# A megakernel of two mixing layers and a mixture of experts: front loop written out, first expert product computed transposed, row weights applied to the results

### What does this kernel compute?

```
def relu2(x):
    return jnp.square(jax.nn.relu(x))
...
x = hidden_states.reshape(-1, H)                       # 2048 tokens, H = 512
... scores, top 8 of 32 experts, weights cw (T, E)
x_lat = x @ fc1_w.T                                    # LAT = 256
h = relu2(jnp.einsum('tl,eil->eti', x_lat, w1))        # INTER = 256
h = h * cw.T[:, :, None]
y_lat = jnp.einsum('eti,eli->tl', h, w2)
routed = y_lat @ fc2_w.T
shared = relu2(x @ shared_up_w.T) @ shared_down_w.T
return (shared + routed).reshape(orig_shape)
...
x = x + _attn(_cond(x, f, f, ...), ...)
x = x + _ffn(_cond2(x, f, f, ...), ...)
```

### Which lines change?

The `Fori` loops of the front become Python loops, with some work moved: TensorE multiplies `ones` by `ones` before the first mean, before the first variance and before the first products (`turn`); VectorE's product of the last quarter of batch 0 moves ahead of a normalisation's multiplications; `center` of the second norm, the sigmoids of the new rows and their stores change places. In the expert stage ScalarE copies both `w1` of a round to one of two fixed buffers (`own_w1`); `m1` takes these as the stationary operand, so that the hidden rows come out transposed, and `t2`, its eviction and its buffers go. ScalarE squares after the relu (`hidden`); VectorE multiplies the rows of the second product by the routing weights while emptying the bank (`result`). VectorE's and ScalarE's expert loops are written out; TensorE's, GpSimd's and the DMA queue's stay as they were.

```diff
-        HB = place(2, 2, INTER)
-        HTB = place(2, 2, KI, P)
+        HTB = place(4, 2, KI, P)
...
+        W1C = (place(2, KL * INTER), DOWNT)
...
-            def m1(i, q, h, e):
+            def m1(i, q, h):
                 pe.wait_ge(S['xT_copied'], i + 1)
-                if not (isinstance(i, int) and i < 2):
-                    pe.wait_ge(S['h_relu'], i - 1)
+                pe.wait_ge(S['w1_copied'], i + 1)
+                if not (isinstance(i, int) and i < 4):
+                    pe.wait_ge(S['h_relu'], i - 3)
                 for c in range(2):
-                    for k in range(KL):
-                        ins = pe.matmul(bank(2 + q % 2)[:, c * INTER:(c + 1) * INTER], XTB[:, q % 2, c, k],
-                                        W1[:, bass.ds(e[c], 1), k].rearrange("p o i -> p (o i)"),
-                                        start=(k == 0), stop=(k == KL - 1))
+                    w = W1C[q % 2][:, c].rearrange("p (k i) -> p k i", k=KL)
+                    for m in range(KI):
+                        for k in range(KL):
+                            ins = pe.matmul(bank(2 + q)[:, (c * KI + m) * P:(c * KI + m + 1) * P],
+                                            w[:, k, m * P:(m + 1) * P], XTB[:, q % 2, c, k],
+                                            start=(k == 0), stop=(k == KL - 1))
                 ins.then_inc(S['m1_mm'], 1)
...
-            def t2(i, q, h):
+            def m2(i, q, h, e):
                 pe.wait_ge(S['h_ready'], i + 1)
-                if not (isinstance(i, int) and i < 2):
-                    pe.wait_ge(S['hT_copied'], i - 1)
-                for c in range(2):
-                    for k in range(KI):
-                        ins = pe.transpose(bank(4 + q % 2)[:, (c * KI + k) * P:(c * KI + k + 1) * P],
-                                           HB[:, q % 2, c, k * P:(k + 1) * P], IDENT)
-                ins.then_inc(S['t2_mm'], 1)
...
                     if not (last and q > 2):
-                        at(m1, 1, known[q + 1])
-                    at(t2, 0)
+                        at(m1, 1)
                     if not (first and q == 0):
-                        at(m2, -1, known[q - 1])
+                        at(m2, -1, known)
...
+            def own_w1(i):
+                if i >= 2:
+                    act.wait_ge(S['m1_mm'], i - 1)
+                for c, e in enumerate(experts(i, mybir.EngineType.Activation)):
+                    ins = act.activation(W1C[i % 2][:, c], W1[:, bass.ds(e, 1)].rearrange("p o k i -> p (o k i)"), ACT.Copy)
+                ins.then_inc(S['w1_copied'], 1)
+
+            def hidden(i):
+                h = HTB[:, i % 4].rearrange("p c k s -> p (c k s)")
                 act.wait_ge(S['m1_mm'], i + 1)
...
+                if i >= 4:
+                    act.wait_ge(S['m2_mm'], i - 3)
+                act.activation(h, bank(2 + i % 4), ACT.Relu).then_inc(S['h_relu'], 1)
+                act.wait_ge(S['h_relu'], i + 1)
+                act.activation(h, h, ACT.Square).then_inc(S['h_ready'], 1)
...
+            own_w1(0)
+            own_w1(1)
+            for i in range(NP):
+                hidden(i)
+                if i + 2 < NP:
+                    own_w1(i + 2)
...
-            def hidden(i, q, h):
-
-                dve.wait_ge(S['h_relu'], i + 1)
+            def result(i):
                 dve.wait_ge(S['meta_ready'], i + 1)
...
+                dve.wait_ge(S['m2_mm'], i + 1)
+                if i >= 4:
+                    for c in range(2):
+                        dve.wait_ge(y_added[(2 * i + c) % RING], 16 * ((2 * i - 8 + c) // RING + 1))
+                w = WS[:, 2 * i:2 * i + 2].rearrange("p (c o) -> p c o", o=1).to_broadcast([P, 2, LAT])
+                dve.tensor_tensor(YO[:, i % 4], bank(6 + i % 2).rearrange("p (c d) -> p c d", c=2), w, ALU.mult)                   .then_inc(S['y_copied'], 1)
...
+            for i in range(NP):
+                if i + 2 < NP:
+                    xT(i + 2)
+                    meta(i + 2)
+                if i >= 1:
+                    result(i - 1)
+            result(NP - 1)
...
-            with pool.Fori(1, B - 1) as b:
-                slots(body_items(b), body_items(b + 1)[0], b, USUAL, True)
+            for b in range(1, B - 1):
+                slots(body_items(b), body_items(b + 1)[0] if b + 1 < B - 1 else last_items[0], b, USUAL, True)
...
             center(1, 1)
-            normalise(1, 1)
-            product(0, 3)
+            normalise(1, 1, lambda: product(0, 3))
...
+            def turn(out, n):
+                for _ in range(n):
+                    for q in range(T // P):
+                        pe.matmul(out[:, q * P:(q + 1) * P], ones, ones, start=True, stop=True)
...
+            pe.wait_ge(S['den_ready'], K)
+            turn(STAT, 4)
             mean(1, 0)
+            turn(bank(0), 4)
             var(1, 0)
+            pe.wait_ge(S['rs1_ready'], 1)
+            turn(bank(3), 4)
             for m in range(3):
                 rkv(0, m)
...
-            with pe.Fori(1, B - 1) as b:
+            for b in range(1, B - 1):
                 iteration(b, True)
```

More of the change, by code:

```diff
@@ L144, in side @@
         def side(b, m):
-            if isinstance(b, int) and b == B - 1:
+            if b == B - 1:
                 return XA[:, 2 + m] if m < 2 else SIGS[:, m - 2]
@@ L149, in side @@
                 return Q2[:, m]
-            return XA[:, m - 2] if isinstance(b, int) and b == B - 2 else NK[:, m - 2]
+            return XA[:, m - 2] if b == B - 2 else NK[:, m - 2]
         def side_made(b, m):
-            if isinstance(b, int) and b >= B - 2:
+            if b >= B - 2:
                 return 8 * (B - 1) + K * (b - B + 2) + m + 1
@@ L158, in direct @@
         def direct(b):
-            return isinstance(b, int) and b >= B - 2
+            return b >= B - 2
         def xs_out(b, m):
-            return XS[:, b, m] if direct(b) else side(b, m)
+            return XS[:, b, m] if direct(b) else XF[:, m]
         at_keys = top[0]
@@ L203, in squares @@
         def squares(which, b):
-            return MR if which == 1 and not (isinstance(b, int) and b == 1) else NR
+            return MR if which == 1 and b != 1 else NR
         def bank(n):
@@ L227, in build @@
             xg_loaded0 xg_loaded1 xg_loaded2 xg_loaded3 meta_ready
-            t1_mm xT_copied m1_mm h_relu h_ready t2_mm hT_copied m2_mm y_copied
+            t1_mm xT_copied m1_mm w1_copied h_relu h_ready m2_mm y_copied
             combined yT_mm yT_ready fc2_loaded fc2_mm out_ready out_stored0
@@ L534, in rows, with experts @@
                 dve.tensor_copy(XLR[:, n, 0:LAT], bank(FG_BANK[n])[:, 0:LAT]).then_inc(S['rows_copied'], 1)
+        def experts(i, engine=mybir.EngineType.PE):
+            return [nc.values_load(EBU[0:1, bass.ds(2 * i + c, 1)], engines=(engine,), min_val=0,
+                                   max_val=E - 1, skip_runtime_bounds_check_because="the routing caps it")
+                    for c in range(2)]
         def part2_pe(pe):
@@ L586, in part2_pe @@
                     ranks()
[L588 to L591, removed]
             def t1(i, q, h):
@@ L630, in m2 @@
                     for k in range(KI):
-                        ins = pe.matmul(bank(6 + q % 2)[:, c * LAT:(c + 1) * LAT], HTB[:, q % 2, c, k],
+                        ins = pe.matmul(bank(6 + q % 2)[:, c * LAT:(c + 1) * LAT], HTB[:, q, c, k],
                                         W2[:, bass.ds(e[c], 1), k].rearrange("p o i -> p (o i)"),
@@ L641, in at @@
                         f(4 * h + q + d, (q + d) % 4, h + (q + d) // 4, *more)
[L643 to L646, removed]
+                    if not (first and q == 0):
+                        known = experts(4 * h + q - 1)
                     if not (last and q > 1):
@@ L661, in part2_pe @@
             pe.wait_ge(S['w2_loaded'], 64)
-            m1(0, 0, 0, experts(0))
+            m1(0, 0, 0)
             four(0, True, False)
@@ L718, in part2_act @@
             shared(3)
-            def relu(i, q, h):
-                act.wait_ge(S['m1_mm'], i + 1)
[L722 to L756, removed]
+            def own_w1(i):
[4 more added lines that the diff above has]
+                ins.then_inc(S['w1_copied'], 1)
@@ new lines, in hidden @@
+            def hidden(i):
+                h = HTB[:, i % 4].rearrange("p c k s -> p (c k s)")
+                act.wait_ge(S['m1_mm'], i + 1)
+                if i >= 4:
[3 more added lines that the diff above has]
+                act.activation(h, h, ACT.Square).then_inc(S['h_ready'], 1)
+            act.wait_ge(S['routed'], 2)
+            act.wait_ge(S['w1_loaded'], 16 * 8)
@@ L757, in part2_act @@
+            act.wait_ge(S['scattered'], 16 * NT * TOPK)
+            act.wait_ge(S['down_mm'], K * B)
+            own_w1(0)
[4 more added lines that the diff above has]
+                    own_w1(i + 2)
             for b in range(B):
@@ L871, in part2_dve, with xT, meta @@
             down(dve, 3)
```

(165 more changed lines are left out.)

3 lines of the change are left out of this document (removed).

### What does the profiler show before the change?

One profiled execution on the slowest core, in us unless ns is written; L12 is line 12 of the kernel. 1 busy time (PEld: TensorE's weight loads), 2 busy tenths in 40 slices (PEclk: granted clock), 3 DMA queues, 4 the chain that ended last, 5 costly groups with the idle time before them and its releaser, 6 DMA issues.

```text
span 1200.6 us, 14213 instructions
## 1 busy us (share of the span) xinstructions
PE 1091.8 (91%) x3686; PEld 644.3 (54%) x3687; DVE 709.3 (59%) x1387; ACT 457.7 (38%) x691; POOL 572.7 (48%) x449
## 2 busy tenths in 40 slices
PE   0269899999989999899999999999999999999938
PEld 0024344444334434545444444468888888888814
DVE  8996559997999799733791000034444444444425
ACT  3464435655564655341211211113333333333401
POOL 3523015513541365200057776627777777777720
PEclk9979899999989999999999999999999999999969
DMA  4553024514551436403015755467777777777585
GB/s 163 171 166 95 0 35 152 166 48 117 160 157 47 114 123 194 125 0 115 26 46 200 274 195 184 161 218 125 123 127 127 127 128 128 128 128 127 79 241 209
DMA packets 126019, 157.58 MB, mean 131 GB/s; under 512 B 8992, under 2 KB 104224, under 8 KB 125984
## 3 DMA queue, kind: packets, MB, share of 16 engines
q1 hardware_dynamic: 94688, 113.63, 30.7%
q0 software_dynamic: 31296, 43.53, 19.5%
HBM read 79.67 MB, written 77.46 MB: 131 GB/s over the span
## 4 chain that ended last, share of the span: by engine, by line
PE 71%; DVE 16%; issue 5%; ACT 2%; POOL 2%; DMA 2%; DVEq 0%; SPq 0%; POOLq 0%; ACTq 0%
PE banks L1636 14%; PE banks L539 12%; PE banks L610 12%; PE banks L631 12%; PE banks L562 9%; PE banks L621 3%; PE banks L600 3%; PE banks L1654 3%; DVE arena L1408 2%; PE banks L522 2%; PE banks L1661 2%; DVE arena L1507 2%; DVE arena L1399 1%; DVE arena L1416 1%; DVE arena L1397 1%
## 5 line engine op out<-in xcount | busy, mean ns | idle before, releaser
L1636 PE MATMUL banks<-arena 128*128 128x512 f32 x896 | 394.9, 601 | 20.1 <-DVE arena L1510 11.7
L484 POOL DMA_INDIRECT sums<-arena x160 | 249.7, 1561 | 113.8 <-ACT arena L739 82.1
L1636 PEld LDWEIGHTS banks<-arena 128*128 128x128 f32 x896 | 172.0, 193 | 240.6 <-issue 225.7
L472 POOL DMA_INDIRECT slots_in<-arena x128 | 129.1, 1008 | 91.4 <-issue 86.9
L610 PE MATMUL banks<-arena 128*128 x640 | 151.5, 380 | 1.0 <-DVE arena L877 1.0
L631 PE MATMUL banks<-arena 128*128 x640 | 151.2, 379 | 0.0
L539 PE MATMUL banks<-arena 128*128 128x512 f32 x320 | 145.1, 601 | 0.7 <-ACT arena L762 0.7
L894 DVE SCALAR_TENSOR_TENSOR arena<-arena 128x256 f32<-128x256 f32 x160 | 72.0, 490 | 87.9 <-ACT arena L724 87.9
L610 PEld LDWEIGHTS banks<-arena 128*128 128x128 f32 x640 | 115.4, 190 | 13.6 <-issue 1.2
L631 PEld LDWEIGHTS banks<-arena 128*128 128x128 f32 x640 | 115.4, 190 | 12.4
L562 PE MATMUL banks<-arena 128*128 128x512 f32 x256 | 114.1, 592 | 0.0
(11 more groups left out here) (180 smaller groups left out, 1323.4 us busy)
## 6 DMA issues: line engine op xcount, KB each, us to landing
slots_in<-arena SPq DMA_DIRECT2D x20, 1120.0 KB, 5.8
arena<-slots_in SPq DMA_DIRECT2D x80, 280.0 KB, 3.2
arena<-fT SPq DMA_DIRECT2D x32, 256.0 KB, 2.9
arena<-w2T SPq DMA_DIRECT2D x4, 2048.0 KB, 12.9
arena<-sums SPq DMA_DIRECT2D x16, 512.0 KB, 8.7
sums<-arena SPq DMA_DIRECT2D x4, 1152.0 KB, 5.6
arena<-xT SPq DMA_DIRECT2D x4, 1024.0 KB, 8.9
arena<-xT POOLq DMA_DIRECT2D x4, 1024.0 KB, 9.0
```

Of the source, the lines that this page charges most:

```text
L472: pool.indirect_dma_start(rows_in, bass.IndirectOffsetOnAxis(ap=POSU[:, n, j:j + 1], axis=0), XLR[:, n], None).then_inc(S['scattered'], 16)
L484: pool.indirect_dma_start(sums[g % RING], bass.IndirectOffsetOnAxis(ap=DESTU[:, g:g + 1], axis=0), YO[:, i % 4, c], None, compute_op=ALU.add)\
L1636: ins = pe.matmul(out, w[:, k, m * P:(m + 1) * P], x[:, k], start=(k == 0), stop=(k == kt - 1))
```

### How fast was the old version?

| | |
|---|---|
| time, median of 3 | 1201.94 us |
| the profiled execution | 1202.21 us, span 1200.6 us |
| TensorE busy | 1091.8 us (91%) |
| VectorE, ScalarE, GpSimd busy | 709.3, 457.7, 572.7 us |
| expert stage, 760 to 1110 us: TensorE busy | 348.50 of 350 us, clock 1.00 |
| the same: VectorE, ScalarE, GpSimd | 154.62, 123.81, 237.00 us |
| chain that ended last: share of TensorE | 71% |

### Did it help?

New time over old: 0.9672, so faster.

The changed kernel takes 1162.56 us (median of 8 runs, 1161.39 to 1164.57) against 1202.06 us; the ratio is 0.9672, with a 95% interval of 0.9662 to 0.9683. The profiled execution has a span of 1161.2 us.

What follows compares the result with a forecast made beforehand. TensorE was taken to bound the expert stage, at 4.34 us per round, 80 times. 1201.9 - 30 (transposes less imperfect hiding) - 7 (front) = 1165 us, range 1148 to 1186.

Steps and rivals of the forecast that it cites:

- The dropped transposes: Expert stage, TensorE: removing the hidden-row transposes saves 0.44 us in each of 80 rounds, 35 us.
- The first product turned round: Expert stage, TensorE: 16 passes of half the length keep the work, neutral if each weight load hides behind 128 columns.
- the 5 us that it allowed for imperfect hiding: Expert stage, TensorE: about 5 us in all for weight loads not fully overlapped, leaving some 30 us of gain.
- The opposite case: Expert stage: weight loads cannot overlap one another, first product 1.73 to 3.04 us, 70 us lost, about 1264 us; slower 0.09.
- The other engines: Expert stage: GpSimd (3.7 us, tightest), ScalarE and VectorE should fit the new round of about 3.95 us.
- The front: Written-out loop before the expert stage: dummy matmuls, earlier normalisation and dropped loop edges give 7 us together, an estimate.
- the dummy matmuls and the earlier normalisation: Front loop, TensorE at a clock of 0.88: these should give back some of this, within 7 us.
- the loop edges: Front loop, written out: dropping them gives a little, within the 7 us.

### Why was the prediction right?

**The main cause.** The kernel became faster because one of the four pieces of work that fill TensorE in every round of the expert stage is gone. The round fell from 4.34 to 3.95 us, the stage from 348.3 to 317.8 us: 30.5 of the 39.4 us of span. Two runs show it. With the new expert stage under the old front the kernel took 1173.16 us against 1203.07, 29.9 us less. With four transposes per round that nobody reads put back into the changed kernel, and everything else as changed, it took 1195.98 us, and the round was 4.39 us: the gain is TensorE's time and not the shorter chain between the engines or the expert loops written out.

**The dropped transposes: right.** The prediction read 0.44 us per round from the starts of neighbouring groups, 35 us in 80 rounds. The four transposes put back cost the same 0.44 us per round and 34.7 us of the stage.

**The first product turned round: right, and this was the step that could have broken the forecast.** It keeps its columns but has 16 passes of 128 where it had 8 of 256, each with its own weight load. The record of a load lasts 190 ns before and 192 after, while a pass has only 1.79 us / 16 = 112 ns. So the records cannot lie end to end: in the changed kernel 16 of them lie within 1.86 us, against 16 x 192 ns = 3.07 us. What the prediction leaned on was a single place in the old trace, where a load issued behind a 128-column transpose let its matmul start 0.10 us later. That one row showed that a load can overlap, and not what 16 in a row would cost: the 5 us that it allowed for imperfect hiding were a guess that came out, with 0.06 us per round measured, 80 x 0.06 = 4.8 us. The old trace had a nearer row that it did not use: the four row transposes of a round, each a pass of 128 columns with its own load (records of 141 ns), took 0.43 us, 108 ns each. The opposite case, loads that serialise at 0.19 us and a kernel of about 1264 us, did not come about.

The Trainium skill, TensorE: Matmul & The Clock Gate, section LDWEIGHTS, puts a load at its columns / 1.2 ns, an estimate of 107 ns for 128 columns; the trace agrees in so far as a load of that length fits behind a pass of 112 ns, which its record of 192 ns does not. The section Back-to-back issue gap of the same page of the Trainium skill says that the spacing of matmuls in a stream is set by load and matmul together. Here 112 ns stand against 1.73 us / 8 = 216 ns for passes of 256 columns: the spacing follows the columns, with some 4 ns a pass on top, and no run here tells whether these are the load's.

**The other engines: right.** ScalarE was put at 2.4 us of work per round; it is busy 167.87 of 280 us, 2.37 us per round of 3.95. GpSimd was called the tightest, with 3.7 us; it did not bind, and from 800 to 1080 us it still waits 36.0 us for results. When it runs down its backlog at the end, its scatters start 1.86 us apart, 3.73 us a pair, so another 0.22 us per round off TensorE would make it the limit.

**The front: the direction was right, the term too small and its parts wrong.** The prediction put 7 us on it, mostly from the dummy matmuls and the earlier normalisation, with "a little" from the loop edges. It read this from a row that it took for the first 100 us of the loop; that row runs from 60 to 160 us, and all but its last 13 us are batch 0, ahead of TensorE's loop. Measured were 9.8 us at the front's end. The dummies are 2.4 us (without them the kernel took 1166.0 us), and together with the reordering of the first batch the start gives 5.7. The two middle batches, which it called a little, give 10.0 us: TensorE's waits for VectorE from the first to the third batch fall from 8.3 (1.22, 1.98 and 5.10) to 2.48 us, and some 4 us more go with the matmuls that ran slow behind those waits. VectorE was the scarce engine there, 211.86 of 240 us busy from 160 to 400 us before and 230.43 after, and the prediction did not look at it. It also missed what comes next: in the last batch a new wait of 12.59 us for VectorE takes some 7 us back, as the change puts 9.46 us of VectorE's work on the batch before ahead of the sums with the output projection that TensorE needs. The tail's 0.8 us was in no term. So the 7 us came near 9.8 by luck, as the sum of a gain of 15.7 us and a loss of 5.9 that the prediction had neither of; that is why 1165 us lies only 2.4 us from the 1162.56 measured.

**Still open:** whether the 10 us of the middle batches come from the loops being written out or from the work that changed its place there; the two were not tried apart. Nor was the old order of VectorE's work tried in the last batch, so what the 7 us lost there would come to at the kernel's end is not shown.

### What carries over to other kernels?

Where TensorE is busy all through a stage, its passes add up: read each piece from the start of one group to the start of the next. A piece that is dropped pays its whole time until the next engine binds, which here would be GpSimd at 3.73 us per round against 3.95. Producing a result already transposed, by swapping the stationary and the moving operand, removed a transpose here at nearly no cost (0.06 of 0.44 us), even with passes of only 128 columns; it needed an engine with time to spare, ScalarE, to copy the weights that are read at a run-time address. Judge a weight load by the spacing of the matmuls behind it and not by the length of its record. And where TensorE waits for VectorE, look at what stands ahead in VectorE's queue before moving work there.

### What did the runs show of the hardware?

Weight-load records overlap one another as well as the matmuls: 16 float32 loads with a mean record of 192 ns fit into 1.86 us.

An idle time of TensorE can cost more than itself, and its length alone does not tell. In the kernel before, a wait of 1.98 us was followed by a mean granted clock of 0.77 from 304 to 308 us, so part of that stretch ran at 1.2 GHz; in the changed kernel waits of 2.48 and 2.61 us left it at 1.00 (336 to 340 and 126 to 130 us). The clock granted from 74 to 78 us of the changed kernel was 0.50, which is 1.2 GHz, after a wait of 6.68 us, although 32 dummy passes had ended just before that wait with the clock at 1.00 (stretch, length, busy of each engine, clock):

```profile
66.00:70.00 4.00, 1.61 (x15) 1.42 (x13) 3.93 (x3) 0.00 (x0) 3.21 (x2) 1.00 1.01 326
70.00:74.00 4.00, 0.00 (x0) 0.00 (x0) 4.00 (x6) 3.67 (x6) 0.00 (x0) 0.75 1.03 352
74.00:78.00 4.00, 3.71 (x5) 1.67 (x6) 4.00 (x9) 4.00 (x6) 0.00 (x0) 0.50 0.03 10
```

So the third group of dummies, which ends before this wait, seems to have bought little: the 72 first matmuls took 33.38 us with the three groups and 33.53 us without. The first two groups did the work: the mean and the variance took 3.70 us each with them and 5.93 and 5.94 us without, 4.5 us in sum, of which 2.3 reached the first products. No run leaves out one group alone.
